# First mixture in 71 slots of 256 rows in place of 39 of 512, with sixteen output buffers of half the size

**Profile.** How to read it: one execution, slowest core, us unless ns; L and a number is a source line. 1 busy time by engine, 2 the same in 40 slices (tenths; PEclk the granted TensorE clock), 3 DMA queues, 4 the chain that set the end, 5 groups by cost and what they waited for, 6 DMA issues and landing times. The chain is left out here.

```text
span 1783.4 us, 24920 instructions
## 1 busy us (share of the span) xinstructions
PE 1292.7 (72%) x7424; PEld 1133.2 (64%) x7424; DVE 1137.1 (64%) x3007; ACT 897.9 (50%) x1519; POOL 835.5 (47%) x826
## 2 busy tenths in 40 slices
PE   2599995446656740379989769989955249999967
PEld 2499995334545530368878659888944237888847
DVE  6878884665646636643322497788776567777744
ACT  1388892115646633332222476666721117777746
POOL 1888881777777775100000010122004777777761
PEclk9899996557989985699999899999965559999988
DMA  5499600444656636011010499700003656888837
GB/s 193 106 271 269 141 1 25 124 129 150 194 158 186 190 100 202 30 36 35 24 48 24 121 270 270 173 1 1 1 19 123 210 182 201 260 258 259 251 119 273
DMA packets 243796, 250.96 MB, mean 141 GB/s; under 512 B 18400, under 2 KB 213728, under 8 KB 238048
## 3 DMA queue, kind: packets, MB, share of 16 engines
q1 hardware_dynamic: 224224, 207.59, 42.5%
q0 software_dynamic: 19456, 41.98, 6.6%
HBM read 125.18 MB, written 124.34 MB: 140 GB/s over the span
## 5 line engine op out<-in xcount | busy, mean ns | idle before, releaser
L987 POOL CAST ls_w_hi<-ls_raw 128x256 fp32r<-128x256 f32 (+1 forms) x10 | 6.1, 607 | 404.5 <-DMA ls_raw<-in_WhhT 285.4
L1340 POOL DMA_INDIRECT rows_out<-L1ex_back,L1ex_to x156 | 155.4, 996 | 54.5 <-issue 46.8
L1340 POOL DMA_INDIRECT rows_out<-L0ex_back,L0ex_to x156 | 156.8, 1005 | 47.6 <-issue 46.7
L404 POOL TENSOR_TENSOR att_e<-att_e,att_q 128x1024 f32<-128x1024 f32 x64 | 150.5, 2373 | 31.2 <-ACT att_e L462 31.2
L1333 POOL DMA_INDIRECT rows_in<-L1ex_made,L1ex_pos x128 | 130.1, 1016 | 57.1 <-issue 38.7
L1333 POOL DMA_INDIRECT rows_in<-L0ex_made,L0ex_pos x128 | 126.0, 984 | 58.1 <-issue 38.7
L1512 ACT ACTIVATE L1ex_u<-L1ex_ps,L1ex_wt 128x512 f32<-128x512 f32 x156 | 107.5, 689 | 58.4 <-PE L1ex_ps L1416 51.1
L1416 PE MATMUL L1ex_ps<-L1ex_x_hi,L1ex_wt 128*128 128x512 f32 x312 | 130.5, 419 | 5.1 <-DVE L1ex_x_lo L1671 3.7
L1087 PE MATMUL ls_ps<-gc_y_hi,ls_w_hi 128*128 128x344 f32 (+2 forms) x334 | 111.9, 335 | 28.8 <-ACT ls_go L1020 18.2
L1679 DVE TENSOR_TENSOR L1ex_u_lo<-L1ex_u,L1ex_u_hi 128x512 fp32r<-128x512 f32 x156 | 108.4, 695 | 36.1 <-ACT L1ex_u_hi L1514 30.8
L512 PE MATMUL att_ps<-att_Wh,att_pT 128*128 128x129 f32 x1024 | 126.2, 276 | 2.7 <-ACT att_pT L481 2.7
(11 more groups left out here) (343 smaller groups left out, 3968.9 us busy)
## 6 DMA issues: line engine op xcount, KB each, us to landing
rows_in<-unused_row SPq DMA_DIRECT2D x16, 4224.0 KB, 36.8
L1ex_wt<-split_weights SPq DMA_DIRECT2D x39, 1028.0 KB, 7.2
L0ex_wt<-split_weights SPq DMA_DIRECT2D x39, 516.0 KB
L0ex_rows<-rows_in SPq DMA_DIRECT2D x39, 264.0 KB, 2.9
L1ex_rows<-rows_in SPq DMA_DIRECT2D x39, 264.0 KB, 3.5
L0ex_made<-rows_out SPq DMA_DIRECT2D x16, 512.0 KB, 7.8
gc_adj<-in_adjT SPq DMA_DIRECT2D x16, 512.0 KB, 3.6
split_weights<-L1ex_wt SPq DMA_DIRECT2D x8, 1024.0 KB, 7.7
```

The lines of the kernel that those rows point to most:

```text
L404: pool.tensor_tensor(e[i % NE][:, :], e[i % NE][:, :], q[i % NQ][:, :], ALU.add).then_inc(s["e_ready"], 1)
L987: pool.tensor_copy(w_hi[w][:, cols], raw[w][:, cols]).then_inc(s["next_hi"], 1)
L1340: pool.indirect_dma_start(d.made[:, :], bass.IndirectOffsetOnAxis(to[j % NY][:, k:k + 1], 0), back[:, j % NY, k * P:(k + 1) * P], None).th ...
```

**Old kernel.**

| | before |
|---|---|
| time, median of 3 runs | 1785.12 us (1784.94 to 1786.31) |
| profiled execution: its own time | 1785.1 us |
| its span in the profile | 1783.4 us |
| mean granted TensorE clock | 0.867 |
| busy: PE, DVE, ACT, POOL | 72%, 64%, 50%, 47% |
| GpSimd's first row send of the first mixture starts | 310.2 us |
| TensorE's first and last work on its slots starts | 404.7 us, 648.9 us |
| GpSimd's first and last store of its outputs starts | 439.3 us, 678.3 us |
| TensorE's longest wait for a slot's rows (one wait) | 11.2 us |
| first load of the third phase | 680.7 us |

**Reference program.**

```python
# L0_ffn: E = 8 experts, K = 2, D = 128, H = 256
xn = layernorm(x) * gamma + beta
logits = xn @ Wr + br
top_vals, top_idx = jax.lax.top_k(logits, 2)
w = softmax(top_vals)
for e in range(8):
    h = gelu(xn @ W1[e] + b1[e])          # 128 -> 256
    y_e = h @ W2[e] + b2[e]               # 256 -> 128
    y = y + y_e * w_full[..., e, None]    # zero where e was not chosen
```

**Modification.** The slot size becomes a property of each mixture: 256 rows for the first, 512 for the second as before. All the buffers of a slot get that width, the number of output buffers NY becomes 32 divided by the tiles of a slot (sixteen for the first mixture, eight for the second), and the names in s that are made after the stage's own semaphores are no longer in the list that is cleared at the stage's end.

```diff
-SLOT_ROWS = 4 * P
+SLOT_TILES = (2, 4)
...
-        self.SLOTS = 2 * c.T // SLOT_ROWS + self.E - 1
+        self.SLOT_ROWS = SLOT_TILES[layer] * P
+        self.SLOTS = 2 * c.T // self.SLOT_ROWS + self.E - 1
...
+    SLOT_ROWS = d.SLOT_ROWS
+    ST, SN = SLOT_ROWS // P, SLOT_ROWS
...
-        NX, NW, NY, UB, NM, NT = 4, 4, 8, 4, 8, 4
-        rows = sbs("rows", [P, GT, ROW], n=NX)
+        NX, NW, NY, UB, NM, NT = 4, 4, 32 // ST, 4, 8, 4
+        rows = sbs("rows", [P, ST, ROW], n=NX)
         wt = sbs("wt", [P, d.WCOLS], F32R, n=NW)
-        x_hi, x_lo = sbs("x_hi", [P, GN], F32R), sbs("x_lo", [P, GN], F32R)
+        x_hi, x_lo = sbs("x_hi", [P, SN], F32R), sbs("x_lo", [P, SN], F32R)
...
-        s.update({n: nc.alloc_semaphore(f"{L}_{n}") for n in [f"went{i}" for i in range(len(PARTS))] + [f"sent{i}" for i in range(NY)]
-                  + [f"stored{i}" for i in range(NT)]})
+        s = {**s, **{n: nc.alloc_semaphore(f"{L}_{n}") for n in [f"went{i}" for i in range(len(PARTS))] + [f"sent{i}" for i in range(NY)]
+                     + [f"stored{i}" for i in range(0 if affine else NT)]}}
...
-                for k in range(GT):
+                for k in range(ST):
                     pool.indirect_dma_start(d.made[:, :], bass.IndirectOffsetOnAxis(to[j % NY][:, k:k + 1], 0),
                                             back[:, j % NY, k * P:(k + 1) * P], None).then_inc(s[f"sent{j % NY}"], 16)
...
-                    m = pe.matmul(ps[:, U_BANK + v % UB, :], w, x, start=(i == 0), stop=(i == 2))
+                    m = pe.matmul(ps[:, U_BANK + v % UB, 0:SN], w, x, start=(i == 0), stop=(i == 2))
...
-                        m = act.activation(to_x[j % 2][:, :], ps[:, X_BANK, :], ACT.Identity, bias=gb[:, 1:2], scale=gb[:, 0:1])
+                        m = act.activation(to_x[j % 2][:, :], ps[:, X_BANK, 0:SN], ACT.Identity, bias=gb[:, 1:2], scale=gb[:, 0:1])
```

More of the change, by code:

```diff
@@ L1115, in __init__ @@
         self.WCOLS = self.BIASES + 8
-        self.rows = c.nc.dram_tensor(f"rows_in{layer}", (self.LAST + SLOT_ROWS, ROW), F32, kind="Internal").ap()
-        self.made = c.nc.dram_tensor(f"rows_out{layer}", (2 * c.T + self.SLOTS * SLOT_ROWS, P), F32, kind="Internal").ap()
+        self.rows = c.nc.dram_tensor(f"rows_in{layer}", (self.LAST + self.SLOT_ROWS, ROW), F32, kind="Internal").ap()
+        self.made = c.nc.dram_tensor(f"rows_out{layer}", (2 * c.T + self.SLOTS * self.SLOT_ROWS, P), F32, kind="Internal").ap()
         self.weights = c.nc.dram_tensor(f"split_weights{layer}", (self.E * P, self.WCOLS), F32, kind="Internal").ap()
     def fills(self):
-        for first in range(0, self.LAST + SLOT_ROWS, self.REGION):
-            many = min(self.REGION, self.LAST + SLOT_ROWS - first)
+        for first in range(0, self.LAST + self.SLOT_ROWS, self.REGION):
+            many = min(self.REGION, self.LAST + self.SLOT_ROWS - first)
             yield self.rows[first:first + many, :].rearrange("(k p) n -> p k n", p=P), many // P
@@ L1188, in stage_mixture @@
         warm = sb("warm", [P, 1])
-        NX, NW, NY, UB, NM, NT = 4, 4, 8, 4, 8, 4
-        rows = sbs("rows", [P, GT, ROW], n=NX)
+        NX, NW, NY, UB, NM, NT = 4, 4, 32 // ST, 4, 8, 4
+        rows = sbs("rows", [P, ST, ROW], n=NX)
         wt = sbs("wt", [P, d.WCOLS], F32R, n=NW)
-        x_hi, x_lo = sbs("x_hi", [P, GN], F32R), sbs("x_lo", [P, GN], F32R)
+        x_hi, x_lo = sbs("x_hi", [P, SN], F32R), sbs("x_lo", [P, SN], F32R)
         u = sbs("u", [P, GN], n=UB)
[L1195 to L1201, removed]
+        x32 = sbs("x32", [P, SN]) if affine else None
+        u_hi, u_lo = sbs("u_hi", [P, HC, SN], F32R), sbs("u_lo", [P, HC, SN], F32R)
+        y = sbs("y", [P, SN])
+        back = sb("back", [P, NY, SN])
+        to = sbs("to", [P, ST], I32, n=NY)
+        goal = sbs("goal", [P, ST], n=NX)
+        aside_i, aside = sb("aside_i", [P, SLOTS * ST], I32), sb("aside", [P, SLOTS * ST])
         ps = ctx.enter_context(nc.psum_tensor(L + "_ps", [P, 8, 512], F32))
@@ L1241, in all_sent_back @@
             for i in range(NY):
-                eng.wait_ge(s[f"sent{i}"], len(range(i, SLOTS, NY)) * GT * 16)
+                eng.wait_ge(s[f"sent{i}"], len(range(i, SLOTS, NY)) * ST * 16)
         @block.sync
@@ L1304, in _ @@
             pool.iota(edge_i[:, :], pattern=[[SLOT_ROWS, FULL]], base=0, channel_multiplier=0)
-            pool.iota(aside_i[:, :], pattern=[[P, SLOTS * GT]], base=2 * c.T, channel_multiplier=1)
+            pool.iota(aside_i[:, :], pattern=[[P, SLOTS * ST]], base=2 * c.T, channel_multiplier=1)
             pool.memset(t_bias[:, :, :], 0.0).then_inc(s["bias_zero"], 1)
@@ L1424, in down @@
                                                   (u_hi[j % 2][:, hc, :], u_lo[j % 2][:, hc, :]))):
-                    m = pe.matmul(ps[:, Y_BANK + j % 2, :], w, a, start=(hc == 0 and i == 0), stop=(hc == HC - 1 and i == 2))
+                    m = pe.matmul(ps[:, Y_BANK + j % 2, 0:SN], w, a, start=(hc == 0 and i == 0), stop=(hc == HC - 1 and i == 2))
                 if hc == HC - 1:
@@ L1499, in take_rows @@
                     for to_x in (x32, x_hi):
-                        m = act.activation(to_x[j % 2][:, :], ps[:, X_BANK, :], ACT.Identity, bias=gb[:, 1:2], scale=gb[:, 0:1])
+                        m = act.activation(to_x[j % 2][:, :], ps[:, X_BANK, 0:SN], ACT.Identity, bias=gb[:, 1:2], scale=gb[:, 0:1])
                 else:
-                    m = act.copy(x_hi[j % 2][:, :], ps[:, X_BANK, :])
+                    m = act.copy(x_hi[j % 2][:, :], ps[:, X_BANK, 0:SN])
                 m.then_inc(s["x_hi_ready"], 1)
@@ L1511, in rectify @@
                     act.wait_ge(s["ulo_ready"], v - UB + 1)
-                last = act.activation(u[v % UB][:, :], ps[:, U_BANK + v % UB, :], act_fn, bias=bias(j, hc))
+                last = act.activation(u[v % UB][:, 0:SN], ps[:, U_BANK + v % UB, 0:SN], act_fn, bias=bias(j, hc))
                 if hc % 2 == 0:
-                    last = act.activation(u_hi[j % 2][:, hc, :], ps[:, U_BANK + v % UB, :], act_fn, bias=bias(j, hc))
+                    last = act.activation(u_hi[j % 2][:, hc, :], ps[:, U_BANK + v % UB, 0:SN], act_fn, bias=bias(j, hc))
                 last.then_inc(s["u_ready"], 1)
@@ L1520, in finish @@
                     act.wait_ge(s["y_turned"], j - 1)
-                act.activation(y[j % 2][:, :], ps[:, Y_BANK + j % 2, :], ACT.Identity, bias=bias(j, HC)).then_inc(s["y_ready"], 1)
+                act.activation(y[j % 2][:, :], ps[:, Y_BANK + j % 2, 0:SN], ACT.Identity, bias=bias(j, HC)).then_inc(s["y_ready"], 1)
             take_rows(0)
@@ L1670, in take_rows @@
                 dve.wait_ge(s["x_hi_ready"], j + 1)
-                dve.tensor_tensor(x_lo[j % 2][:, :], x32[j % 2][:, :] if affine else ps[:, X_BANK, :], x_hi[j % 2][:, :].bitcast(F32), ALU.subtract).then_inc(s["x_lo_ready"], 1)
+                dve.tensor_tensor(x_lo[j % 2][:, :], x32[j % 2][:, :] if affine else ps[:, X_BANK, 0:SN], x_hi[j % 2][:, :].bitcast(F32), ALU.subtract).then_inc(s["x_lo_ready"], 1)
             def split(j, hc):
@@ L1676, in split @@
                 if hc % 2:
-                    dve.tensor_copy(u_hi[j % 2][:, hc, :], u[v % UB][:, :]).then_inc(s["uhi_ready"], 1)
+                    dve.tensor_copy(u_hi[j % 2][:, hc, :], u[v % UB][:, 0:SN]).then_inc(s["uhi_ready"], 1)
                     dve.wait_ge(s["uhi_ready"], j * (HC // 2) + hc // 2 + 1)
-                dve.tensor_tensor(u_lo[j % 2][:, hc, :], u[v % UB][:, :], u_hi[j % 2][:, hc, :].bitcast(F32), ALU.subtract).then_inc(s["ulo_ready"], 1)
+                dve.tensor_tensor(u_lo[j % 2][:, hc, :], u[v % UB][:, 0:SN], u_hi[j % 2][:, hc, :].bitcast(F32), ALU.subtract).then_inc(s["ulo_ready"], 1)
             def address(j):
@@ L1683, in address @@
                 if j >= NY:
-                    dve.wait_ge(s[f"sent{j % NY}"], (j // NY) * GT * 16)
+                    dve.wait_ge(s[f"sent{j % NY}"], (j // NY) * ST * 16)
                 r = rows[j % NX]
@@ L1688, in address @@
                 dve.wait_ge(s["goal_ready"], j + 1)
-                dve.tensor_tensor(to[j % NY][:, :], goal[j % NX][:, :], aside[:, j * GT:(j + 1) * GT], ALU.min).then_inc(s["to_ready"], 1)
+                dve.tensor_tensor(to[j % NY][:, :], goal[j % NX][:, :], aside[:, j * ST:(j + 1) * ST], ALU.min).then_inc(s["to_ready"], 1)
             def take_back(j):
@@ L1693, in take_back @@
                 if j >= NY:
-                    dve.wait_ge(s[f"sent{j % NY}"], (j // NY) * GT * 16)
-                dve.tensor_copy(back[:, j % NY, :], ps[:, BACK_BANK, :]).then_inc(s["back_ready"], 1)
+                    dve.wait_ge(s[f"sent{j % NY}"], (j // NY) * ST * 16)
+                dve.tensor_copy(back[:, j % NY, :], ps[:, BACK_BANK, 0:SN]).then_inc(s["back_ready"], 1)
             take_rows(0)
```

**Estimate beforehand.** GpSimd's stores bound the first mixture's loop; with the change, 71 slots of 3.65 us from 405 us (259 us) plus 8 us put the last store at 672 us, not 679, saving 7 of 18 us: 1778 us, range 1766 to 1792.

**After the run.** The kernel now needs 0.91% more time.

| | before | after |
|---|---|---|
| time, median of 6 runs | 1785.03 us (1781.35 to 1786.31) | 1802.49 us (1795.38 to 1807.22) |
| ratio to before, 95% interval | | 1.0091, 1.0074 to 1.0107 |
| profiled execution: its own time, its span | 1785.1, 1783.4 us | 1804.22, 1802.2 us |
| mean granted TensorE clock | 0.867 | 0.853 |
| last store of the first mixture starts | 678.3 us | 698.5 us |

The kernel is 0.9% slower, by 17 us at the medians. The loss arises in the slot loop: between the two profiled executions the spans differ by 18.8 us and the last store's start by 20.2 us.

The account below looks back on a forecast made before the run.

Parts of the forecast that it names:

- GpSimd bounds the loop before: First mixture's slot loop: GpSimd is the limit, issuing 156 indirect stores and 32 row sends at 1.28 us a piece.
- 14 stores fewer are worth up to 18 us: GpSimd's chain in the first mixture: 142 stores for 156 end it 18 us earlier if GpSimd stays fed.
- TensorE's wait of 11 us for the last part's rows goes: First mixture: the last row sends go out sooner, which should take away TensorE's 11 us wait.
- The chain within a slot takes 3.5 us: One 256-row slot: 1.6 us TensorE, 1.4 us activations, 0.5 us subtract and step back, 3.5 us for 5.65 us before.
- 3.65 us a slot: First mixture's slot loop: time taken per slot, 71 of them from 405 us on making 259 us.
- 3.75 us for the loads: Row and weight loads of a slot, issued 1.2 us apart after the addresses four slots back, ask for up to 3.75 us.
- the last store as forecast, 672 us: End of the first mixture's slot loop: last store out at about 672 us, not 679, after 8 us for drain and last stores.
- The load's 4.9 us: Weight load of a slot in the first mixture: takes about 4.9 us to land.
- The rival, weights that arrive too late: Loads four slots ahead arrive late: 3.9 us a slot, last store ends at 690 us, kernel 1796 us; slower given 0.20.
- the total of 37 MB: Weights loaded grow from 20 to 37 MB, given with the rival of loads no longer arriving in time.

**Why the prediction was wrong.**

The main cause of the outcome: halving the slots cut the time between the start of a weight load and its use from 8.5 us to 4.5 us, while the load stayed at 516 KB. With six row and six weight buffers it took 4.5 us at the median and 5.4 us at most to land; in the changed kernel itself up to 5.0 us went by from the issue of a load to the end of TensorE's wait for it. TensorE waited last for weights in 37 of 71 slots and nine times for rows, its clock fell to 1.2 GHz behind such waits, and a slot took 3.95 us. With two more row buffers alone, which let the weight load start 1.85 us earlier, every slot but the first three took 3.5 us, and the kernel fell from 1802.49 to 1777.05 us, below the 1784.77 us of the kernel before.

Point by point:

- **GpSimd bounds the loop before: right.** The prediction took GpSimd, with 39 indirect DMAs in 50 us, as the limit. With six row and six weight buffers the kernel of 512-row slots took 1783.74 us beside 1783.19 us without them, ratio 1.0007 (0.9993 to 1.0021): earlier loads brought it nothing.
- **14 stores fewer are worth up to 18 us: the size was an upper bound that a slot's chain does not allow.** With the loads in time, by six row buffers, GpSimd was fed until 600 us; then the 3.5 us slots came too slowly, the last store started at 669.2 us, and 9.1 us of the 18 were had.
- **TensorE's wait of 11 us for the last part's rows goes: right.** The last row send starts at 493.5 us instead of 511.5 us, and TensorE's longest wait for rows is 1.2 us. In its place came nine short ones, 4.6 us in all.
- **The chain within a slot takes 3.5 us: right.** Undisturbed slots take 3.51 us, and the parts came too: with six row buffers one slot has 1.57 us of TensorE's work, 1.42 us of activations and 0.53 us for the subtract and the step back, against 1.6, 1.4 and 0.5. An ACTIVATE takes 475 ns for 256 columns, 0.69 of the 688 ns for 512, and the VectorE subtract 425 ns against 691 ns. By the Trainium skill, "VectorE: DVE Perf Modes", section "The TRN2 errata", reads from SBUF on these two engines pay a cost per instruction that does not depend on size, so small tiles pay it more often; the subtract, with 0.62 of its time for half the columns, agrees.
- **3.65 us a slot, between 3.5 us for the chain and 3.75 us for the loads: the step that failed.** It measured 3.95 us, 21 us more over 71 slots, of the 26 us between the last store as forecast, 672 us, and as measured, 698.5 us. Most of the other 5 us is the start: the slots were counted from 405 us, where the transposes of the first slot's rows begin in the kernel before, and the first product starts at 411.7 us. Missing in the 3.65 us were two things. A mean of two limits is no estimate where both act: some slots are late and no slot is early, since nothing goes below 3.5 us. And no term stood for what a late load does to TensorE's clock.
- **The load's 4.9 us: a wrong reading, near by luck.** It was read as the landing of the weight loads, but the view covers all transfers of the weight tile, and the landings it has are those of the eight stores that write the split weights to HBM before the loop; no landing of a weight load is in the trace of the kernel before. Where the profile has some, a weight load took 4.5 us at the median with six of each buffer, and 5.0 us in the kernel of 512-row slots with six of each. How 4.9 us led to 3.75 us a slot was not said; slots whose successor's weights were late took mostly 3.8 to 4.1 us.
- **The clock, which the sum left out: about 14 us.** In one stretch of the trace 2.0 us of idle time before a slot, in place of 1.4, are followed by slow matmuls later in that slot, and the next slot, at a granted clock of 0.50, takes 4.7 us. With six matmuls more per slot, whose results are overwritten, the clock stayed at 1.00 in all windows from 450 to 650 us, and the kernel took 1788.76 us instead of 1802.5 us although 40 slots still waited for weights: 13.7 us of the 25.4 us between the changed kernel and the one with six row buffers. The Trainium skill, "TensorE: Matmul & The Clock Gate", section "HAM oscillation — how this bites in real kernels", tells of such a chain, short groups of matmuls between DMA waits that let the clock fall again and again. The trace agrees, though the waits here, at most 2.0 us, were shorter than those of the kernel told of there: 0.81 to 0.88 in the windows from 450 to 650 us of the changed kernel, and 1.00 in all of them with six row buffers.
- **The rival, weights that arrive too late, named with 3.9 us a slot, 690 us and 1796 us, is what came**, a little worse: 3.95 us, 698.5 us, 1802.5 us. It was priced nearly right, in part by luck, as it had no term for the clock, which was half of the loss, and it was given a chance of 0.20. That reason was the right one; the total of 37 MB that the rival gave with it was not: with more buffers the same bytes went through at 238 to 241 GB/s instead of 206 to 222.

What is not settled: why the kernel with late loads spreads over 12 us from run to run. The slow slots come in no fixed places, but no run isolates that. Whether six weight buffers with four row buffers are worth some microseconds (1795.95 us against 1802.49 us) is open too. A kernel that issues the weight load ahead of the row load was not tried.

**What to carry to other kernels.**

When a loop's step shrinks, its prefetch distance in microseconds shrinks with it, while a load of fixed size does not: compute distance x new step time, less the lag from the freeing event to the issue, and set it against the landing time before counting any gain. Here it went from 8.5 to 4.5 us, against landings of 3.3 to 5.4 us. Look at what stands ahead of the load in its queue; here it was not the weights' own four buffers but the row load queued before them, which waited for a later event. And where a late load can occur, price TensorE's clock as well: about half of the loss was there.

**What the runs showed of the hardware.**

TensorE's clock fell from 2.4 to 1.2 GHz behind waits of 1.5 to 2.0 us ahead of a slot's first product, and twice behind the usual 1.4 us with a further 0.7 us for late rows inside the slot. It did not fall each time: after a wait of 1.84 us at 544.65 us the granted clock stayed at 1.00 until 551.6 us. With 1.4 us of idle time in every slot of 3.5 us, and no late load, it stayed at 2.4 GHz from 450 to 650 us.

GpSimd's indirect stores of 128 rows took 0.96 us each, 38 to 40 indirect DMAs in 50 us, in every kernel where it was fed, and did not slow down while the DMA share rose from 0.54 to 0.85.

Late loads cost about as much again through the clock. Six more matmuls in each slot, which kept it at 1.00, took the time from 1802.49 to 1788.76 us; two more row buffers, which ended the lateness as well, took it to 1777.05 us.
